# Attention's second run: small uses in a new order, reciprocals made in PSUM, values copied out of PSUM by ScalarE

## The chip, the cores and the metric

The kernel runs on one core of a Trainium2 chip. The metric is the device time of the kernel in microseconds, lower is better. All times here are in microseconds unless marked ns.

## The reference

The whole program is two layers: mixture of experts, attention, mixture of experts, then a channel-mixing stage, a state-space stage and channel mixing again. The change touches only the part of attention behind the projections. Its input is a tensor of 8 batches x 512 tokens x 256 channels, and per batch 16 heads of 64:

```python
q, k, v = (split(q), split(k), split(v))          # (b, 16, 512, 64)
q = _head_rmsnorm(q, q_gamma)
k = _head_rmsnorm(k, k_gamma)
sim = jnp.einsum('bhid,bhjd->bhij', q, k)
sim = jnp.tanh(sim / SOFTCLAMP) * SOFTCLAMP       # SOFTCLAMP = 50
sim = sim * DIM_HEAD ** (-0.5)
attn = jax.nn.softmax(sim, axis=-1)
out = jnp.einsum('bhij,bhjd->bhid', attn, v)
out = out.transpose(0, 2, 1, 3).reshape(b, n, HEADS * DIM_HEAD)
return out @ Wo                                    # added to x outside
```

## The kernel before

`project_heads` (attention's first run) writes queries, keys and values to memory. `attend` (the second run) reads them back. It walks over 8 batches (n), and in each over 8 pairs of heads (p); m is the running number of a pair. The first and the last batch are written out, batches 1 to 6 are a loop. Each engine has a program of its own, and semaphores order them.

A pair is done in two halves, a = 0 and a = 1, of two blocks of 128 keys each. Keys lie on partitions, the 512 queries along the free dimension.

- **TensorE**, per half: the scores of two key blocks for both heads (three products each, since queries and keys are split into a rounded part and a rest), into the two banks of `pS` for each block; then the value matmuls of the half before (`values`, into `pO`, 128 x 512, one bank for a whole pair); then, in most halves, one small use of `px`.
- **ScalarE**, per half: two tanh (L1193, from `pS` into `pr`) and one exponential over both blocks (L1198, in place in `pr`). Ahead of a pair it waits until the values of two pairs back are through (`pv_ready`) and GpSimd has added up the pair that used the same buffer of `pr` (`added`).
- **GpSimd**: per pair three additions over the key blocks into `total` (L1172, L1176).
- **VectorE**: for the next pair it transposes the queries in 32 x 32 blocks into `flat` in PSUM and splits them (`turn_q`, L1079 to L1083), the same for the keys (`turn_k`, L1090 to L1094); it copies `pO` into `raw` (`keep_raw`, L1103), which frees `pO` for the next pair's values; and it does its side of the small uses.
- **SyncE** issues the loads of the pair four ahead, behind `k_turned` and `pv_ready`, and the store of the batch before in slot 7, behind `px_free`.

The small uses share the two banks of `px`, in turn. There are 14 per batch (`USES`):

- `sums` (twice, for pairs 0 to 3 and 4 to 7): 16 matmuls with a column of ones turn `total` into the softmax denominators, 8 rows in one bank (L1247). VectorE makes the reciprocal into `rec` (L1108), rounds it into `rec_both` (L1111), and puts the rest into other rows of `rec_both` (L1113).
- `spread` (8 times, one per pair): one matmul copies a pair's two reciprocal rows to all 128 partitions (L1251), and VectorE multiplies `raw` with it into `o` ("division" here, L1117).
- `out` (4 times, one per 128 tokens): 8 x 2 matmuls with `wo` project all pairs, 256 wide, and VectorE adds the result to `x_all` (L1122). The page counts 512 of these matmuls in all.

A list written out by hand, `later` and `own`, gives each use its slot (pair, half). Uses in `later` belong to the batch before, those in `own` to the batch at hand. Numbered by half (0 to 15): spreads 0 to 3 in halves 0 to 3, `sums` 1 in half 4, nothing in half 5, spreads 4 to 7 in halves 6 to 9, `out` 0 to 3 in halves 10 to 13, `sums` 0 of the batch at hand in half 14, nothing in half 15. TensorE does the use of a half behind that half's value matmuls. VectorE does the one of a = 0 behind `turn_k` of the next pair, and the one of a = 1 in the next pair's round, between `turn_q` and `keep_raw`. Behind the last batch an epilogue does all uses of `later` once more.

Of the kernel before, what the change touches and what calls it, by code (L numbers as in the profile page):

```python
# [5 lines left out]
F32 = mybir.dt.float32  # L6
BF16 = mybir.dt.bfloat16
F32R = mybir.dt.float32r
U32 = mybir.dt.uint32
ALU = mybir.AluOpType  # L10
# [3 lines left out]
P = 128  # L14
# [934 lines left out]
def attend(nc, const, x_all, out_dram, qkv_dram, wo_dram, gamma_dram):  # L949
# [10 lines left out]
    with ExitStack() as ctx:  # L960
# [10 lines left out]
        total = s.sb("total", [P, PAIRS, 2, SEQ])  # L971
        raw = s.sb("raw", [P, PAIRS, SEQ])
        o = s.sb("o", [P, PAIRS, SEQ])
        rec = s.sb("rec", [P, SEQ])
        rec_both = s.sb("rec_both", [P, SEQ], F32R)
        column = s.sb("column", [P, 2, 32])
        second = s.sb("second", [P, 1])
        spread = s.sb("spread", [P, 4, 2, DH], F32R)
# [15 lines left out]
        def row(p, v):  # L994
            return 32 * (2 * (p % 2) + v) + p // 2 % 2


        later = [((0, 0), "spread", 0), ((0, 1), "spread", 1), ((1, 0), "spread", 2), ((1, 1), "spread", 3),
                 ((2, 0), "sums", 1), ((3, 0), "spread", 4), ((3, 1), "spread", 5), ((4, 0), "spread", 6), ((4, 1), "spread", 7),
                 ((5, 0), "out", 0), ((5, 1), "out", 1), ((6, 0), "out", 2), ((6, 1), "out", 3)]  # L1000
        own = [((7, 0), "sums", 0)]

        def use_at(n, slot, half):

            for k, (place, what, which) in enumerate(later + own):
                if place == (slot, half):
                    if isinstance(n, int) and n == 0:
                        return (what, n, which, k - len(later), (k - len(later)) % 2) if k >= len(later) else None
                    return what, (n if k >= len(later) else n - 1), which, USES * n + (k - len(later)), (k - len(later)) % 2
            return None  # L1010

        def epilogue(step):
            for k, (place, what, which) in enumerate(later):
                step(what, BATCH - 1, which, USES * BATCH + (k - len(later)), (k - len(later)) % 2)

        def over_batches(eng, batch):
            batch(0)
# [7 lines left out]
        with nc.Block() as block:  # L1025

            @block.sync
            def _(sp):
                def load_qk(n, p):
                    for c in range(4):  # L1030
                        rows = slice(32 * c, 32 * c + 32)
                        sp.dma_start(qk[rows, p % 4].rearrange("i a (b j) -> i (a b) j", j=32),
                                     qkv_dram[bass.ds(n, 1), p, 0:2, :, rows].rearrange("n a (b i) j -> i (n a b) j", i=32)
                                     ).then_inc(qk_landed[p % 4], 16)

                def load_v(n, p):
                    sp.dma_start(vs[:, p % 4], qkv_dram[bass.ds(n, 1), p, 2].rearrange("n (t p) d -> p (n t) d", p=P)
                                 ).then_inc(v_landed[p % 4], 16)

                def store(n):  # L1040
                    sp.dma_start(out_dram[bass.ds(n * SEQ, SEQ), :].rearrange("(t p) d -> p t d", p=P),
                                 x_all[:, bass.ds(n, 1)].rearrange("p g t d -> p (g t) d")).then_inc(stored, 16)

                def batch(n):
                    for p in range(PAIRS):
                        m = PAIRS * n + p
                        if not (isinstance(n, int) and n == BATCH - 1 and p >= PAIRS - 4):
                            coming = (n, p + 4) if p < 4 else (n + 1, p - 4)
                            wait_at(sp, k_turned, m + 1, ready)
                            load_qk(*coming)  # L1050
                            wait_at(sp, pv_ready, m + 3, ready)
                            load_v(*coming)
                        if p == 7 and not (isinstance(n, int) and n == 0):
                            wait_at(sp, px_free, USES * n + 2, ready)
                            store(n - 1)

                load_qk(0, 0)
                sp.dma_start(gamma[:], gamma_dram).then_inc(landed, 16)
                load_v(0, 0)
                for p in range(1, 4):  # L1060
                    load_qk(0, p)
                    load_v(0, p)
                sp.dma_start(wo[:], wo_dram).then_inc(wo_landed, 16)
                over_batches(sp, batch)
                sp.wait_ge(px_free, USES * BATCH + 2)
                store(BATCH - 1)
                sp.wait_ge(stored, 16 * BATCH)

            @block.vector
            def _(dve):  # L1070
# [23 lines left out]
                    dve.tensor_tensor(kT_lo[:, v, :], flat[:], kT[:, v, :].bitcast(F32), ALU.subtract  # L1094
                                      ).then_inc(k_free, 1)

                def keep_raw(n, p):
                    m = PAIRS * n + p
                    wait_at(dve, pv_ready, m + 3, ready)
                    if not (isinstance(n, int) and n == 0):  # L1100

                        wait_at(dve, divided, m + (1 - PAIRS), ready)
                    dve.tensor_copy(raw[:, p, :], pO[:]).then_inc(raw_kept, 1)  # L1103

                def use(what, n, which, number, bank):
                    wait_at(dve, px_psum, number + 1, ready)
                    if what == "sums":
                        dve.reciprocal(rec[:], px[:, bank, :]).then_inc(rec_made, 1)  # L1108
                        wait_at(dve, rec_made, 2 * n + which + 1, ready)
                        dve.sem_inc(px_free, 1)  # L1110
                        dve.tensor_copy(rec_both[:], rec[:]).then_inc(rec_rounded, 1)  # L1111
                        wait_at(dve, rec_rounded, 2 * n + which + 1, ready)
                        dve.scalar_tensor_tensor(out=rec_both[:], in0=rec_both[:].bitcast(F32), scalar=second[:, 0:1], in1=rec[:],  # L1113
                                                 op0=ALU.mult, op1=ALU.add).then_inc(rec_ready, 1)
                    elif what == "spread":
                        wait_at(dve, raw_kept, PAIRS * n + which + 1, ready)
                        dve.tensor_tensor(o[:, which, :], raw[:, which, :], px[:, bank, :], ALU.mult).then_inc(divided, 1)  # L1117
                        wait_at(dve, divided, PAIRS * n + which + 1, ready)
                        dve.sem_inc(px_free, 1)
                    else:  # L1120
                        x = x_all[:, bass.ds(n, 1), which, :].rearrange("p g d -> p (g d)")
                        dve.tensor_tensor(x, x, px[:, bank, 0:D], ALU.add).then_inc(px_free, 1)  # L1122

                def batch(n):
                    for p in range(PAIRS):
                        coming = None if last_pair(n, p) else (n, p + 1) if p + 1 < PAIRS else (n + 1, 0)
                        if coming:
                            turn_q(*coming)
                        if not (isinstance(n, int) and n == 0 and p == 0):
                            here = use_at(*((n, p - 1, 1) if p else (n - 1, PAIRS - 1, 1)))  # L1130
                            if here:
                                use(*here)
                            keep_raw(*((n, p - 1) if p else (n - 1, PAIRS - 1)))
                        if coming:
                            turn_k(*coming)
                        here = use_at(n, p, 0)
                        if here:
                            use(*here)
# [19 lines left out]
                dve.tensor_scalar(second[:], second[:], -1.0, None, ALU.mult).then_inc(setup, 1)  # L1158
                dve.wait_ge(setup, 4)
                over_batches(dve, batch)  # L1160
                keep_raw(BATCH - 1, PAIRS - 1)
                epilogue(use)

            @block.gpsimd
# [25 lines left out]
            def _(act):  # L1190
# [4 lines left out]
                def exp(m, p, a):  # L1195
                    wait_at(act, tanh_ready, GT * m + (2 * a + 4), ready)
                    keys = pr[:, p % 2, :, 2 * a:2 * a + 2, :]
                    act.activation(keys, keys, ACT.Exp, scale=CLAMP * DH ** -0.5).then_inc(exp_ready, 1)  # L1198

                def batch(n):  # L1200
                    for p in range(PAIRS):
                        m = PAIRS * n + p
                        wait_at(act, pv_ready, m + 1, ready)
                        wait_at(act, added, 3 * m + 3, ready)
                        for a in range(2):
                            tanh(m, p, 2 * a)
                            tanh(m, p, 2 * a + 1)
                            exp(m, p, a)

                act.sem_inc(tanh_ready, 2)  # L1210
                over_batches(act, batch)

            @block.tensor
            def _(pe):
# [22 lines left out]
                        last.then_inc(pv_ready, 1)  # L1237

                def use(what, n, which, number, bank):
                    wait_at(pe, px_free, number + 1, ready)  # L1240
                    if what == "sums":
                        wait_at(pe, added, 3 * PAIRS * n + (12 * which + 18), ready)
# [5 lines left out]
                                                     skip_group_check=True)  # L1248
                    elif what == "spread":
                        wait_at(pe, rec_ready, 2 * n + (which // 4 + 1), ready)  # L1250
                        last = pe.matmul(px[:, bank, :], spread[:, which % 4].rearrange("p v d -> p (v d)"), rec_both[:], start=True, stop=True)  # L1251
                    else:
                        wait_at(pe, divided, PAIRS * n + PAIRS, ready)
                        tokens = slice(which * P, (which + 1) * P)
# [1026 lines left out]
```

## Time and profile before

| | |
|---|---|
| median of 3 runs | 2664.59 (2662.28 to 2668.45) |
| the profiled execution's own time | 2664.69 |
| its span, first to last instruction | 2663.0 |
| first score matmul of attention's second run | 775.1 |
| its last addition to `x_all` starts | 1448.2 |
| TensorE busy, share of the whole span | 2119.7, 80% |
| VectorE | 1616.1, 61% |
| ScalarE | 1189.0, 45% |
| GpSimd | 1154.3, 43% |

The busy times are of the whole program, most of which the change doesn't touch. What counts is the stretch from 775 to 1448. A row of the timeline merges neighbours of one kind (x8: eight instructions); its second number is then the time from the start of the first to the end of the last. What stands in brackets is how long the engine was idle before it, and what it waited for.

### The profile page before, as it was taken

What the parts mean: (1) busy time and instruction counts of PE and PEld (TensorE: products, weight loads), DVE (VectorE), ACT (ScalarE), POOL (GpSimd) and SP (SyncE); (2) the same over time, 40 slices, a digit from 0 to 9 for tenths busy, and PEclk for the clock granted to TensorE, in tenths of its full rate; (3) what the DMA queues carried; (4) which work ended last, traced back from release to release, by engine and by line L of the source; (5) the groups of instructions that cost most, each with busy time, mean ns of one, the idle gap of its engine ahead of it and who ended that gap; (6) DMA issues with size and microseconds to landing.
All of it is one profiled execution on the core that took longest, in us unless ns stands there. A gap on an engine that the chain in (4) does not pass through costs nothing. (4 is left out here: it accounts for less than half of the span.)

```text
span 2663.0 us, 50589 instructions
## 1 busy us (share of the span) xinstructions
PE 2119.7 (80%) x14924; PEld 1484.3 (56%) x14924; DVE 1616.1 (61%) x2431; ACT 1189.0 (45%) x1396; POOL 1154.3 (43%) x712
## 2 busy tenths in 40 slices
PE   4079994999949999999996329996779943999968
PEld 1069993777824444444544129995555522666646
DVE  4933333676647667766674863333764577666667
ACT  2012222666649777776781102221224423666622
POOL 2025442777838667666672014442001121444400
PEclk9579996999979999999998759998889975999989
DMA  4949953666665434444430819983211100000001
GB/s 148 345 147 300 300 145 110 189 193 197 190 153 101 80 72 90 90 79 79 76 67 26 311 61 293 301 261 74 79 37 48 56 24 24 28 28 32 24 28 48
DMA packets 513027, 328.36 MB, mean 123 GB/s; under 512 B 278817, under 2 KB 479905, under 8 KB 500257
## 3 DMA queue, kind: packets, MB, share of 16 engines
q1 hardware_dynamic: 494496, 301.95, 38.8%
q0 software_dynamic: 18432, 25.18, 5.0%
q8 instruction: 53, 0.87, 0.1%
q14 instruction: 46, 0.37, 0.0%
HBM read 230.60 MB, written 100.66 MB: 124 GB/s over the span
## 5 line engine op out<-in xcount | busy, mean ns | idle before, releaser
L1176 POOL TENSOR_TENSOR attn_total<-attn_total,attn_pr 128x1024 f32<-128x1024 f32 x128 | 309.5, 2418 | 146.1 <-ACT attn_pr L1198 137.5
L1193 ACT ACTIVATE attn_pr<-attn_pS 128x1024 f32<-128x1024 f32 x256 | 247.6, 1019 | 173.1 <-PE attn_pS L1220 172.4
L1234 PE MATMUL attn_pO<-attn_pr,attn_vs 128*64 128x512 f32 x1024 | 248.0, 604 | 18.2 <-DVE attn_raw L1103 10.4
L1198 ACT ACTIVATE attn_pr<-attn_pr 128x2048 f32<-128x2048 f32 x128 | 244.9, 1913 | 9.8
L869 POOL TENSOR_TENSOR heads_rn<-heads_ss,const_minus_half 128x16 f32<-128x16 f32 x64 | 208.1, 3264 | 77.2 <-DVE heads_ss L825 76.4
L631 PE MATMUL moe_b_pH<-moe_b_xgT,moe_b_w 128*128 128x128 f32 x1536 | 186.2, 281 | 0.0
L631 PE MATMUL moe_a_pH<-moe_a_xgT,moe_a_w 128*128 128x128 f32 x1536 | 185.0, 280 | 0.0
L631 PEld LDWEIGHTS moe_b_pH<-moe_b_xgT,moe_b_w 128*128 128x128 f32 x1536 | 177.4, 194 | 7.9 <-issue 7.9
L631 PEld LDWEIGHTS moe_a_pH<-moe_a_xgT,moe_a_w 128*128 128x128 f32 x1536 | 176.2, 193 | 7.9 <-issue 7.9
L1172 POOL TENSOR_TENSOR attn_total<-attn_pr 128x1024 f32<-128x1024 f32 x64 | 152.0, 2376 | 60.6 <-ACT attn_pr L1198 60.0
L938 PE MATMUL heads_pc<-heads_w,heads_xT 128*128 128x512 f32 x384 | 153.3, 399 | 8.7 <-DVE heads_xT_lo L818 8.7
L702 DVE TENSOR_TENSOR moe_b_hb<-moe_b_pH,moe_b_b 128x1024 f32<-128x1024 f32 x48 | 58.8, 1225 | 164.1 <-PE moe_b_pH L631 164.1
L702 DVE TENSOR_TENSOR moe_a_hb<-moe_a_pH,moe_a_b 128x1024 f32<-128x1024 f32 x48 | 58.8, 1225 | 163.1 <-PE moe_a_pH L631 163.1
L938 PE MATMUL heads_pc<-heads_w,heads_xT_lo 128*128 128x512 f32 x384 | 153.7, 400 | 0.0
L938 PE MATMUL heads_pc<-heads_w_lo,heads_xT 128*128 128x512 f32 x384 | 153.1, 399 | 0.0
L882 ACT ACTIVATE heads_qkv<-heads_pc 128x512 f32<-128x512 f32 x192 | 113.5, 591 | 84.8 <-PE heads_pc L938 84.7
L1220 PE MATMUL attn_pS<-attn_qT,attn_kT 64*128 64x512 f32 x512 | 116.0, 446 | 35.1 <-DMA attn_wo<-in_wo 33.7
L1234 PEld LDWEIGHTS attn_pO<-attn_pr,attn_vs 128*64 128x64 f32 x1024 | 65.3, 136 | 138.3 <-issue 123.1
L829 DVE TENSOR_TENSOR heads_qkv<-heads_qkv,heads_rn 128x1024 f32<-128x1024 f32 x64 | 78.4, 1225 | 75.2 <-POOL heads_rn L869 75.2
L1256 PE MATMUL attn_px<-attn_wo,attn_o 128*128 128x256 f32 x512 | 120.7, 391 | 3.0 <-DVE attn_o L1117 2.0
L1962 POOL TENSOR_TENSOR mamba_scan_xw<-mamba_xs,mamba_weight 128x512 f32 x32 | 33.5, 1048 | 198.0 <-PE mamba_scan_p_y L2085 158.5
L1256 PEld LDWEIGHTS attn_px<-attn_wo,attn_o 128*128 128x128 f32 x512 | 96.9, 194 | 38.7 <-issue 24.9
(415 smaller groups left out, 4796.2 us busy)
## 6 DMA issues: line engine op xcount, KB each, us to landing
moe_a_w<-in_w SPq DMA_DIRECT2D x48, 1024.0 KB, 6.1
qkv<-heads_qkv SPq DMA_DIRECT2D x96, 512.0 KB, 3.3
moe_b_w<-in_w SPq DMA_DIRECT2D x48, 1024.0 KB, 6.1
attn_qk<-qkv SPq DMA_DIRECT2D x256, 128.0 KB, 3.1
attn_vs<-qkv SPq DMA_DIRECT2D x64, 256.0 KB, 2.9
moe_a_w<-in_w SPq DMA_DIRECT2D x48, 256.0 KB, 8.8
moe_b_w<-in_w SPq DMA_DIRECT2D x48, 256.0 KB, 8.4
all_x<-x SPq DMA_DIRECT2D x16, 512.0 KB, 6.3
```

The costliest lines, as they stand in the source:

```text
L631: last = pe.matmul(pH[:, v, j, :], w1[:, u, c, j * P:(j + 1) * P], xgT[:, v, c, :], start=(c == 0), stop=(c == KC - 1))
L702: dve.tensor_tensor(hb[:, u % 2], pH[:, u % 2], bias, ALU.add).then_inc(h_biased, 1)
L869: pool.tensor_tensor(rn[:, t, a], ss[:, t, a], const.minus_half[:, 0:HEADS], ALU.pow).then_inc(rn_ready, 1)
L882: act.activation(qkv[:, t, j // 2, heads, :], pc[:, j, :].rearrange("p (h d) -> p h d", d=DH), ACT.Copy).then_inc(chunk_kept, 1)
L938: last = pe.matmul(pc[:, j, :], x[:, c, tokens], by[:, c, columns], start=(c == 0 and m == 0), stop=(c == KC - 1 and m == 2))
L1172: pool.tensor_tensor(total[:, p], pr[:, b, :, 0, :], pr[:, b, :, 1, :], ALU.add).then_inc(added, 1)
L1176: pool.tensor_tensor(total[:, p], total[:, p], pr[:, b, :, j, :], ALU.add).then_inc(added, 1)
L1193: act.activation(pr[:, p % 2, :, j, :], pS[:, j % 2], ACT.Tanh).then_inc(tanh_ready, 1)
L1198: act.activation(keys, keys, ACT.Exp, scale=CLAMP * DH ** -0.5).then_inc(exp_ready, 1)
L1220: last = pe.matmul(pS[:, j % 2, v, :], keys[rows, p % 2, j * P:(j + 1) * P], queries[rows, p % 2, :], start=(k == 0), stop=(k == 2))
L1234: last = pe.matmul(pO[rows, :], vs[:, p % 4, j, rows], pr[:, p % 2, v, j, :], start=(j == 0), stop=(j == GT - 1))
L1256: last = pe.matmul(px[:, bank, 0:D], o[:, p, tokens], wo[:, p, :], start=(p == 0), stop=(p == PAIRS - 1))
```

## The change

Four edits in `attend`:

1. One list, `order`, replaces `later` and `own`; its last field says whether the use belongs to the batch before. By half: spreads 1 and 2 in halves 0 and 1, `sums` 1 in 2, spread 3 in 3, nothing in 4, spreads 4 to 7 in 5 to 8, `out` 0 to 2 in 9 to 11, `sums` 0 of the batch at hand in 12, `out` 3 in 13, nothing in 14, spread 0 of the batch at hand in 15. The first of its own batch in time is number 0 (`FIRST_USE`). Where a use doesn't exist (batch 0 has no batch before, the epilogue no batch behind), a placeholder `"none"` counts the semaphores on.
2. The reciprocal is written over the sums in `px`; `rec` is gone. `rec_both` gets two slices, one for each group of four pairs. `px_free` is raised after the last of the three steps, not after the first.
3. `keep_raw` moves from VectorE to ScalarE, as an activation with Copy, behind the first exponential of the next pair, ahead of its third tanh.
4. The store waits for a `px_free` that is two higher.

```diff
-        rec = s.sb("rec", [P, SEQ])
-        rec_both = s.sb("rec_both", [P, SEQ], F32R)
+        rec_both = s.sb("rec_both", [P, 2, SEQ], F32R)
...
+        order = [((0, 0), "spread", 1, 1), ((0, 1), "spread", 2, 1), ((1, 0), "sums", 1, 1), ((1, 1), "spread", 3, 1),
+                 ((2, 1), "spread", 4, 1), ((3, 0), "spread", 5, 1), ((3, 1), "spread", 6, 1), ((4, 0), "spread", 7, 1),
+                 ((4, 1), "out", 0, 1), ((5, 0), "out", 1, 1), ((5, 1), "out", 2, 1), ((6, 0), "sums", 0, 0),
+                 ((6, 1), "out", 3, 1), ((7, 1), "spread", 0, 0)]
+        FIRST_USE = 11
...
         def epilogue(step):
+            for k, (place, what, which, old) in enumerate(order[:FIRST_USE + 2]):
+                step(what if old else "none", BATCH - 1, which, USES * BATCH + (k - FIRST_USE), (k - FIRST_USE) % 2)
...
-                            wait_at(sp, px_free, USES * n + 2, ready)
+                            wait_at(sp, px_free, USES * n + 4, ready)
...
-                def keep_raw(n, p):
-                    m = PAIRS * n + p
-                    wait_at(dve, pv_ready, m + 3, ready)
-                    if not (isinstance(n, int) and n == 0):
-                        wait_at(dve, divided, m + (1 - PAIRS), ready)
-                    dve.tensor_copy(raw[:, p, :], pO[:]).then_inc(raw_kept, 1)
...
                     wait_at(dve, px_psum, number + 1, ready)
-                    if what == "sums":
-                        dve.reciprocal(rec[:], px[:, bank, :]).then_inc(rec_made, 1)
+                    if what == "none":
+                        dve.wait_ge(px_free, number + 2)
+                        dve.sem_inc(px_free, 1)
+                    elif what == "sums":
+                        rec, both = px[:, bank, :], rec_both[:, which, :]
+                        dve.reciprocal(rec, rec).then_inc(rec_made, 1)
                         wait_at(dve, rec_made, 2 * n + which + 1, ready)
+                        dve.tensor_copy(both, rec).then_inc(rec_rounded, 1)
+                        wait_at(dve, rec_rounded, 2 * n + which + 1, ready)
+                        dve.scalar_tensor_tensor(out=both, in0=both.bitcast(F32), scalar=second[:, 0:1], in1=rec,
+                                                 op0=ALU.mult, op1=ALU.add).then_inc(rec_ready, 1)
+                        wait_at(dve, rec_ready, 2 * n + which + 1, ready)
                         dve.sem_inc(px_free, 1)
-                        dve.tensor_copy(rec_both[:], rec[:]).then_inc(rec_rounded, 1)
-                        wait_at(dve, rec_rounded, 2 * n + which + 1, ready)
-                        dve.scalar_tensor_tensor(out=rec_both[:], in0=rec_both[:].bitcast(F32), scalar=second[:, 0:1], in1=rec[:],
-                                                 op0=ALU.mult, op1=ALU.add).then_inc(rec_ready, 1)
...
+                def keep_raw(n, p):
+                    m = PAIRS * n + p
+                    wait_at(act, pv_ready, m + 3, ready)
+                    if not (isinstance(n, int) and n == 0):
+                        wait_at(act, divided, m + (1 - PAIRS), ready)
+                    act.activation(raw[:, p, :], pO[:], ACT.Copy).then_inc(raw_kept, 1)
...
                             tanh(m, p, 2 * a + 1)
                             exp(m, p, a)
+                            if not a and not (isinstance(n, int) and m == 0):
+                                keep_raw(*((n, p - 1) if p else (n - 1, PAIRS - 1)))
...
+                    if what == "none":
+                        pe.wait_ge(px_psum, number)
+                        pe.sem_inc(px_psum, 1)
+                        return
                     wait_at(pe, px_free, number + 1, ready)
...
-                        last = pe.matmul(px[:, bank, :], spread[:, which % 4].rearrange("p v d -> p (v d)"), rec_both[:], start=True, stop=True)
+                        last = pe.matmul(px[:, bank, :], spread[:, which % 4].rearrange("p v d -> p (v d)"), rec_both[:, which // 4, :], start=True, stop=True)
```

## Rows read from the trace of the kernel before

**Rows 1.** Busy time per engine in one stretch (PE, PEld, DVE, ACT, POOL; clock, DMA).

```profile
1020.00:1100.00 80.00, 74.80 (x410) 38.63 (x410) 55.69 (x71) 58.41 (x46) 54.59 (x24) 1.00 0.41 79
```

**Rows 2.** Waits in the whole stage: waiting, releaser, total us, times, longest.

```profile
PE attn_px L1251 <- DVE attn_rec_both L1113: 21.7, 13, 4.9
...
PE attn_pO L1234 <- DVE attn_raw L1103: 10.4, 12, 0.9
...
PE attn_px L1256 <- DVE attn_o L1117: 2.0, 6, 0.3
```

**Rows 3.** Timeline of TensorE in one loop batch: start, duration, instruction, idle before.

```profile
1090.17 0.47 PE L1251 MATMUL attn_px<-attn_rec_both,attn_spread 128*128 128x512 f32 x1 [1.31 <-DVE attn_rec_both L1113]
...
1099.47 0.51 PE L1220 MATMUL attn_pS<-attn_qT,attn_kT 64*128 64x512 f32 x2
...
1103.43 0.51 PE L1220 MATMUL attn_pS<-attn_qT,attn_kT 64*128 64x512 f32 x2
...
1108.75 0.50 PE L1220 MATMUL attn_pS<-attn_qT,attn_kT 64*128 64x512 f32 x2
...
1110.34 1.94 PE L1234 MATMUL attn_pO<-attn_pr,attn_vs 128*64 128x512 f32 x8
1112.21 0.50 PE L1220 MATMUL attn_pS<-attn_qT,attn_kT 64*128 64x512 f32 x2
...
1138.12 0.50 PE L1220 MATMUL attn_pS<-attn_qT,attn_kT 64*128 64x512 f32 x2
...
1145.23 0.50 PE L1220 MATMUL attn_pS<-attn_qT,attn_kT 64*128 64x512 f32 x2
...
1173.15 0.47 PE L1251 MATMUL attn_px<-attn_rec_both,attn_spread 128*128 128x512 f32 x1 [1.30 <-DVE attn_rec_both L1113]
```

**Rows 4.** Timeline of ScalarE in the same batch, one half.

```profile
1109.81 1.94 ACT L1193 ACTIVATE attn_pr<-attn_pS 128x1024 f32<-128x1024 f32 x2 [1.37 <-PE attn_pS L1220]
1111.84 1.92 ACT L1198 ACTIVATE attn_pr<-attn_pr 128x2048 f32<-128x2048 f32 x1
1113.66 1.92 ACT L1193 ACTIVATE attn_pr<-attn_pS 128x1024 f32<-128x1024 f32 x2
```

**Rows 5.** Timeline of ScalarE in batch 0, tanh of two halves in turn.

```profile
827.50 1.92 ACT L1193 ACTIVATE attn_pr<-attn_pS 128x1024 f32<-128x1024 f32 x2
...
831.27 1.92 ACT L1193 ACTIVATE attn_pr<-attn_pS 128x1024 f32<-128x1024 f32 x2
```

**Rows 6.** Timeline of ScalarE in attention's first run (L882 is a copy).

```profile
563.91 1.07 ACT L888 ACTIVATE heads_sq<-heads_qkv 128x1024 f32<-128x1024 f32 x1 [0.27 <-ACT heads_qkv L882]
564.88 0.57 ACT L882 ACTIVATE heads_qkv<-heads_pc 128x512 f32<-128x512 f32 x1
```

**Rows 7.** Groups of ScalarE's instructions, whole run: count, busy us, mean ns.

```profile
L1198 ACT ACT_TABLE_LOAD x1 | 1.3, 1283 | 0.0
```

**Rows 8.** Two lines of VectorE: min/median/max ns, first and last start.

```profile
L1113 DVE SCALAR_TENSOR_TENSOR attn_rec_both<-attn_rec_both,attn_second,attn_rec x16: 750/2658/2897, 840.1 to 1426.3; 128x512 fp32r<-128x512 f32 x16
...
L1083 DVE SCALAR_TENSOR_TENSOR attn_qT_lo<-attn_flat,attn_scale,attn_qT x64: 750/751/753, 760.1 to 1386.8; 128x512 fp32r<-128x512 f32 x64
```

**Rows 9.** Timeline of VectorE in the same loop batch.

```profile
1096.46 0.73 DVE L1079 STREAM_TRANSPOSE attn_flat<-attn_qk 128x512 f32<-128x512 f32 x1 [0.67 <-issue]
...
1098.82 0.68 DVE L1117 TENSOR_TENSOR attn_o<-attn_raw,attn_px 128x512 f32<-128x512 f32 x1
1099.99 0.69 DVE L1103 COPY attn_raw<-attn_pO 128x512 f32<-128x512 f32 x1 [0.49 <-DVE attn_o L1117]
...
1110.52 3.35 DVE L1108 RECIPROCAL attn_rec<-attn_px 128x512 f32<-128x512 f32 x1
1114.00 0.43 DVE L1111 CAST attn_rec_both<-attn_rec 128x512 fp32r<-128x512 f32 x1
1114.54 2.65 DVE L1113 SCALAR_TENSOR_TENSOR attn_rec_both<-attn_rec_both,attn_second,attn_rec 128x512 fp32r<-128x512 f32 x1
```

**Rows 10.** Timeline of VectorE in the epilogue, an addition to the output.

```profile
1444.76 0.42 DVE L1122 TENSOR_TENSOR all_x<-all_x,attn_px 128x256 f32<-128x256 f32 x1 [3.03 <-PE attn_px L1256]
```

More of the change, by code:

```diff
@@ L995, in row @@
             return 32 * (2 * (p % 2) + v) + p // 2 % 2
[L998 to L1001, printed above, removed]
+        order = [((0, 0), "spread", 1, 1), ((0, 1), "spread", 2, 1), ((1, 0), "sums", 1, 1), ((1, 1), "spread", 3, 1),
[3 more added lines that the diff above has]
+        FIRST_USE = 11
         def use_at(n, slot, half):
-            for k, (place, what, which) in enumerate(later + own):
+            for k, (place, what, which, old) in enumerate(order):
                 if place == (slot, half):
-                    if isinstance(n, int) and n == 0:
-                        return (what, n, which, k - len(later), (k - len(later)) % 2) if k >= len(later) else None
-                    return what, (n if k >= len(later) else n - 1), which, USES * n + (k - len(later)), (k - len(later)) % 2
+                    number = USES * n + (k - FIRST_USE)
+                    if isinstance(n, int) and n == 0 and old:
+                        return ("none", n, which, number, (k - FIRST_USE) % 2) if k > FIRST_USE else None
+                    return what, (n - 1 if old else n), which, number, (k - FIRST_USE) % 2
             return None
         def epilogue(step):
-            for k, (place, what, which) in enumerate(later):
-                step(what, BATCH - 1, which, USES * BATCH + (k - len(later)), (k - len(later)) % 2)
+            for k, (place, what, which, old) in enumerate(order[:FIRST_USE + 2]):
+                step(what if old else "none", BATCH - 1, which, USES * BATCH + (k - FIRST_USE), (k - FIRST_USE) % 2)
         def over_batches(eng, batch):
@@ L1064, in _ @@
                 over_batches(sp, batch)
-                sp.wait_ge(px_free, USES * BATCH + 2)
+                sp.wait_ge(px_free, USES * BATCH + 4)
                 store(BATCH - 1)
@@ L1132, in batch @@
                                 use(*here)
-                            keep_raw(*((n, p - 1) if p else (n - 1, PAIRS - 1)))
                         if coming:
@@ L1160, in _ @@
                 over_batches(dve, batch)
-                keep_raw(BATCH - 1, PAIRS - 1)
+                use(*use_at(BATCH - 1, PAIRS - 1, 1))
                 epilogue(use)
@@ L1208, in batch @@
                             exp(m, p, a)
+                            if not a and not (isinstance(n, int) and m == 0):
+                                keep_raw(*((n, p - 1) if p else (n - 1, PAIRS - 1)))
                 act.sem_inc(tanh_ready, 2)
                 over_batches(act, batch)
+                keep_raw(BATCH - 1, PAIRS - 1)
             @block.tensor
```

## The prediction

> **What bounds the kernel now.** The change touches one stage, the second run of attention (scores, softmax, values, output projection; some 670 of 2663 us). I read first the busy time in a stretch inside it: in 80 us TensorE is busy 74.8, VectorE 55.7, ScalarE 58.4, GpSimd 54.6, at the full granted clock [rows 1]. TensorE paces the stage, so only its idle time and its own work can be gained or lost. The list of waits names that idle time [rows 2]: 21.7 us for the rounded reciprocals, 10.4 for the copy of values out of PSUM, 2.0 for the division. All three are VectorE being late.
>
> Then the timeline of one batch, engine by engine. A batch is 16 halves of pairs, numbered 0 to 15, pair 0 being halves 0 and 1. From one half's first score matmul to the next's TensorE takes 3.46 us with no small use (1108.75 to 1112.21), 3.96 with a spread, 5.32 with sums, 7.11 with an output block [rows 3]. A batch holds 8 spreads, 2 sums, 4 blocks and 2 empty halves: 8 x 3.96 + 2 x 5.32 + 4 x 7.11 + 2 x 3.46 = 77.7. The period is 1173.15 - 1090.17 = 83.0 [rows 3]. So VectorE's lateness costs 5.3 us in each batch.
>
> ScalarE's timeline holds the danger. Its first tanh starts 1.06 after the half's first score matmul, the exponential 2.03 later, what follows can start 1.82 after that: 3.85 per half [rows 3, 4]. In batch 0, where no old uses exist, ScalarE runs without a gap at 3.77 per half [rows 5]. Against TensorE's 3.46 to 3.96 there is almost no room, except in the halves with sums or blocks.
>
> **The change part by part.**
>
> *The copy of values leaves VectorE.* 64 copies of 0.69, one per pair [rows 9]; VectorE gets some 0.6 per pair back. That ends the 10.4 us of waits for it.
>
> *The copy arrives on ScalarE.* Nearest row: a PSUM to SBUF copy of 128x512 there takes 0.57 [rows 6]; neighbours overlap by 0.10 (1111.84 + 1.92 against 1113.66, rows 4), so it uses about 0.48 of the engine. It stands between a pair's first exponential and its third tanh, and TensorE's next value matmuls wait for both it and the exponential. Its own inputs are ready: the previous pair's value matmuls end 1.59 + 1.87 = 3.46 after the half's start [rows 3], the exponential at 1.06 + 2.03 + 1.92 = 5.01. A pair takes ScalarE 7.70 + 0.48 = 8.18, and TensorE with two spreads 7.92. The value matmuls of a half come 1.6 after the start of the next half. I follow both stretches without blocks from the last half where ScalarE was idle, with 0.1 for a semaphore:
> - From half 14 (empty) over 15 and 0 to the copy in half 0. TensorE wants it at 3.46 + 2 x 3.96 + 1.6 = 12.98. ScalarE: 1.06 + 2 x 3.85 + 0.48 to half 0's tanh, 2.03 + 1.82 + 0.57 to the copy's end, 0.1: 13.76. Lost 0.78; the sums in half 2 absorb what is left.
> - From half 4 (empty) to the copy in half 8; the first block is in half 9. TensorE: 3.46 + 4 x 3.96 + 1.6 = 20.90. ScalarE: 1.06 + 4 x 3.85 + 2 x 0.48 + 4.42 + 0.1 = 21.94. Lost 1.04.
>
> Together 1.8 per batch, seven times from batch 1 on: 12.5. In batch 0 ScalarE is saturated, so the six copies ahead of half 13 cost their full 0.48; the sums, now in half 12, hold it for another 0.6 (1.87 + 1.86 + 1.06 = 4.8 on TensorE between two tanh groups, against 3.77 + 0.48 on ScalarE): 3.5. Below, nothing may be lost outside batch 0, if each half has more slack than my arithmetic; above, the copy takes 0.57 plus the 0.27 that ScalarE idles when it waits for its own predecessor [rows 6], 0.84. I take 0.48, as no wait of the copy is for something late.
>
> A rule speaks against this part. The Trainium skill (ScalarE: Activation LUTs, Rules for kernel authors) sends simple elementwise work to VectorE, as faster per element. For this shape the trace disagrees, 0.57 against 0.69 [rows 6, 9]. Were ScalarE no faster than 0.69, 0.59 net, 41 exposed copies would pay 0.11 more each and the time be 2654.
>
> *Reciprocals in PSUM.* Reciprocal: 3.48 from start to the next start [rows 9], its input lies in PSUM already; for a PSUM destination the nearest row is the transpose, which writes PSUM in 0.73 [rows 9]; cost 0, at most 0.1. Cast: 0.43 now, from PSUM 0.69 like the copy, +0.26. Last step (scalar_tensor_tensor): median 2.66, at best 0.75, at most 2.90 [rows 8]: slow where GpSimd's additions run beside it. The same operation with one operand in PSUM takes 0.75 in the median of 64, beside the same additions [rows 8]. Bounds 0.75 and 2.9; I take 0.75, which is the like row. Chain: 3.48 + 0.80 + 0.75 in place of 3.48 + 0.54 + 2.65. The Trainium skill (GPSIMD Engine Reference, Specifications) says that GpSimd's SBUF interfaces are shared with VectorE and contend with its instructions of two SBUF inputs; rows 8 agree.
>
> *The bank is held longer.* It comes free after the last step, and VectorE waits there for its own result, 0.49 as after a division (1098.82 + 0.68 to 1099.99, rows 9). Behind it stand the transposes of pair 3. From the start of half 3: 0.2 + 3.48 + 0.80 + 0.75 + 0.49 for the chain, 2.36 for the queries, 1.17 for a division, 2.3 for the keys: 11.55. TensorE wants the keys at 3.96 + 3.46 + 3.96 = 11.38, plus what ScalarE has made it lose by then. It just fits: cost 0, at most 0.3 per batch. Behind sums 0 (half 12) stand a block and an empty half; 4 us are spare.
>
> *New order.* The first user of a chain comes later: sums 1 in half 2, with half 3's spread reading the other slice of rec_both, and its own first spread in half 5; sums 0 in half 12, spread in half 15. That ends the 21.7 less the 4.9 of the tail, the longest of that wait [rows 2]. The sums of pairs 4 to 7 move from half 4 to half 2: the old batch's last exponential ends 1.1 into the new one, the matmuls come at 11.4, between them GpSimd has two additions: free. SP's store waits for two more uses, and nothing stands behind it that is urgent; its DMAs are the same.
>
> *Tail.* Half 14 is empty instead of 5.32 long, but ScalarE paces it: -1.0. Cast +0.3. The placeholder for sums 0 puts the last two blocks in one bank, so the last waits for the add before it, 0.42 [rows 10] and some 0.2 of signalling: +0.6. Five divisions follow the chain instead of four, the first while TensorE makes the next spread. Net 0.
>
> **Sum.** Idle time removed: 16.8 + 10.4 + 2.0 = 29.2, and 5.3 - 29.2/6 = 0.4 in each of six loop batches that rows 2 do not name, 2.4: together 31.6. Lost on ScalarE 12.5 + 3.5. Net gain 15.6. The profiled execution took 2664.7 (span 2663.0), the median of the runs is 2664.6, practically the same: 2664.7 - 15.6 = **2649**.
>
> **Rivals.**
> - *The copy is hidden.* Only batch 0 pays: 31.6 - 3.5 = 28, 2637. Against it stands 8.18 over 7.92 along five halves. 0.08.
> - *The copy costs up to 0.84.* 35 copies in the stretches and 6 in batch 0 pay up to 0.36 more: 14.8, 2664. At 0.7 the gain is 7. 0.14, of which 0.05 within 0.2%.
> - *The other side: ScalarE becomes a worse bound than VectorE was.* Same place, exponential, copy, third tanh; if the copy's two waits, for values and for the old division, show a latency of their own. From 15.6/41 + 0.48 = 0.86 per copy on there is no gain; with one more 0.27, 1.11, the run takes 2675. Against: both semaphores are long satisfied. 0.04.
> - *The copy reloads the activation table*: two loads of 1.28 [rows 7] per pair on a full ScalarE, 164 us, 2813. Against: the stage has one load for all its tanh and exponentials [rows 7]. 0.02. The Trainium skill (ScalarE: Activation LUTs, Table sets: the hidden batching unit) says that copy is in every set; no row here shows it for this one.
> - *GpSimd still slows the last step*: that part does nothing. The chain is 2.0 longer, keys of pair 3 come at 13.5, TensorE waits 2 in each of seven batches: gain 1 to 2, 2663. Against: the 64 like rows. 0.04.
> - *Part of the gain is handed back* at pair 3's keys (0.3 per batch) or in late halves that I count as recovered: gain 6 to 10, 2657. 0.08.
>
> My forecast keeps 0.60; its own range is 2645 to 2653. Within 0.2% (5.3 us, about what a measurement can tell from no change): 0.05 + 0.04 = 0.09. Slower: 0.04 + 0.02 = 0.06. Faster: 0.85. The range 2640 to 2660 reaches toward the hidden copy and takes in one of up to 0.75.
>
> **What the profile would show.** The last reciprocal step at 0.75 in all 16; TensorE's waits for reciprocals down to the tail's; a period near 79.5 (77.7 + 1.8); ScalarE without a gap over halves 14 to 1 and 4 to 8; TensorE waiting up to 0.8 for the copy in the half behind an even one; batch 0 some 3.5 longer; no table load in the loop. The prediction is wrong if the copy uses more than 0.7 of ScalarE, or the last step stays above 2 us.

## The result, and the profile after

The changed kernel takes 2648.29 us (median of 5 runs, 2647.33 to 2654.19), against 2664.59 before. The ratio is 0.9952, 95% interval 0.9939 to 0.9965: faster by 16.3 us, where 15.6 and 2649 were forecast. A later set of runs of the same kernel gave 0.9950 (0.9936 to 0.9964).

The profiled execution took 2653.04, only 11.7 less than that of before. Inside it, attention's second run (first score matmul to the start of the last addition to `x_all`) went from 673.1 (775.1 to 1448.2) to 657.9 (775.3 to 1433.2), 15.2 less. The rest lies in the state-space stage, which the change doesn't touch: its first scan product on GpSimd starts 18.2 earlier than before, its last only 13.3. I therefore read every kernel below by the length of this stage in its own trace ("stage"), beside the ratio of its times. Two executions of the changed kernel gave a stage of 657.9 and 656.9, so 1 us is what such a length can tell; that 1 us lies in the end of the stage, shown below.

The same 80 us as [rows 1]:

```profile
1020.00:1100.00 80.00, 78.11 (x430) 39.67 (x428) 51.28 (x67) 65.05 (x57) 57.47 (x25) 1.00 0.44 85
```

TensorE is busy 78.1 instead of 74.8; VectorE has lost work, ScalarE gained it. The waits of the stage, against [rows 2]:

```profile
PE attn_pO L1244 <- ACT attn_raw L1205: 17.5, 41, 0.8
...
PE attn_px L1265 <- DVEq L1114: 4.7, 1, 4.7
PE attn_pO L1244 <- ACT attn_pr L1197: 4.6, 8, 2.3
...
PE attn_px L1261 <- POOL attn_total L1175: 2.4, 1, 2.4
```

The reciprocals are waited for once, in the tail. The copy, now on ScalarE, is waited for 41 times, the 35 + 6 places that the prediction listed. GpSimd appears as a new releaser, once. Groups of instructions (count, busy us, mean ns, idle before):

```profile
L1205 ACT ACTIVATE attn_raw<-attn_pO 128x512 f32<-128x512 f32 x64 | 37.0, 578 | 2.0 <-PE attn_pO L1244 2.0
L1111 DVE SCALAR_TENSOR_TENSOR attn_rec_both<-attn_rec_both,attn_second,attn_px 128x512 fp32r<-128x512 f32 x16 | 12.0, 747 | 1.4
L1109 DVE CAST attn_rec_both<-attn_px 128x512 fp32r<-128x512 f32 x16 | 11.1, 692 | 1.4
```

TensorE in a loop batch, against [rows 3]: half 3, its successor one batch later, and between them the five value matmuls that waited.

```profile
1093.38 0.50 PE L1230 MATMUL attn_pS<-attn_qT,attn_kT 64*128 64x512 f32 x2
...
1102.91 1.94 PE L1244 MATMUL attn_pO<-attn_pr,attn_vs 128*64 128x512 f32 x8 [0.53 <-ACT attn_raw L1205]
...
1111.06 1.94 PE L1244 MATMUL attn_pO<-attn_pr,attn_vs 128*64 128x512 f32 x8 [0.21 <-ACT attn_raw L1205]
...
1119.21 1.94 PE L1244 MATMUL attn_pO<-attn_pr,attn_vs 128*64 128x512 f32 x8 [0.30 <-ACT attn_raw L1205]
...
1157.00 1.94 PE L1244 MATMUL attn_pO<-attn_pr,attn_vs 128*64 128x512 f32 x8 [0.53 <-ACT attn_raw L1205]
...
1165.15 1.94 PE L1244 MATMUL attn_pO<-attn_pr,attn_vs 128*64 128x512 f32 x8 [0.29 <-ACT attn_raw L1205]
...
1172.76 0.50 PE L1230 MATMUL attn_pS<-attn_qT,attn_kT 64*128 64x512 f32 x2
```

The period is 1172.76 - 1093.38 = 79.4, forecast 79.5. The waits fall in halves 5, 7, 9 (1.04 together) and 15, 1 (0.82); forecast were 1.04 and 0.78. ScalarE at the first of them, against [rows 4], and then in batch 0, against [rows 5]:

```profile
1100.37 1.92 ACT L1197 ACTIVATE attn_pr<-attn_pr 128x2048 f32<-128x2048 f32 x1
1102.19 0.58 ACT L1205 ACTIVATE attn_raw<-attn_pO 128x512 f32<-128x512 f32 x1
1102.67 1.94 ACT L1192 ACTIVATE attn_pr<-attn_pS 128x1024 f32<-128x1024 f32 x2
...
831.25 1.94 ACT L1192 ACTIVATE attn_pr<-attn_pS 128x1024 f32<-128x1024 f32 x2 [0.53 <-PE attn_pS L1230]
```

The copy uses 0.48 of the engine (1102.19 to 1102.67), with no gap on either side. In batch 0 the tanh group that began at 827.50 begins at 831.25: 3.75 later, 0.2 of it from the later start of the stage, so 3.5 as forecast. By the first tanh of batch 1 (839.95 before, 843.07 after) only 2.9 is left, since the kernel before holds ScalarE for its own sums one half later, in half 14.

The end of the stage:

```profile
1398.49 4.79 POOL L1175 TENSOR_TENSOR attn_total<-attn_total,attn_pr 128x1024 f32<-128x1024 f32 x2 [1.90 <-ACT attn_pr L1197]
...
1403.43 3.34 PE L1261 MATMUL attn_px<-attn_total,attn_column 128*32 128x512 f32 x16 [2.35 <-POOL attn_total L1175]
...
1406.83 3.37 DVE L1107 RECIPROCAL attn_px<-attn_px 128x512 f32<-128x512 f32 x1 [4.37 <-PE attn_px L1261]
...
1428.98 0.42 DVE L1122 TENSOR_TENSOR all_x<-all_x,attn_px 128x256 f32<-128x256 f32 x1 [3.03 <-PE attn_px L1270]
...
1429.46 3.72 PE L1270 MATMUL attn_px<-attn_wo,attn_o 128*128 128x256 f32 x16 [0.51 <-DVEq L1104]
...
1433.22 0.42 DVE L1122 TENSOR_TENSOR all_x<-all_x,attn_px 128x256 f32<-128x256 f32 x1 [3.81 <-PE attn_px L1270]
```

GpSimd's last addition ends at 1403.28, 16.65 earlier than before (1419.93); from there to the last addition to `x_all` it takes 29.94 instead of 28.29. Here 1.65 was given back. TensorE's wait of 2.35 is no part of it, as it ends with that addition. The parts are the 16 sums matmuls, which take 3.34 where they took 1.92 before, and the fifth division (0.55 more between the first spread and the first block, 4.91 against 4.36); the other differences come to -0.3. The windows show TensorE's granted clock (third column from the end) at 0.57 over the sums matmuls, about the lower of its two levels, 1.2 GHz.

```profile
1403.40:1406.80 3.40, 3.37 (x17) 0.78 (x17) 0.00 (x0) 0.00 (x0) 0.00 (x0) 0.57 0.00 0
```

The same matmuls in the kernel before, and in the second execution of the changed kernel:

```profile
1420.32 1.92 PE L1247 MATMUL attn_px<-attn_total,attn_column 128*32 128x512 f32 x16 [0.41 <-DVEq L1119]
...
1403.74 1.92 PE L1261 MATMUL attn_px<-attn_total,attn_column 128*32 128x512 f32 x16 [2.35 <-POOL attn_total L1175]
```

So the same program, after the same wait, has the slow clock in one execution and not in the other. In the second the tail takes 29.0, and only 0.7 is given back: the slow clock there is not a cost that every execution pays.

### The profile page after: what moved, and what is told of

It is laid out like the page before. It is cut to its first block and busy times, and to the rows that moved or that the text cites. A ratio compares the mean times of both kernels' runs of the same rounds, so it can differ in the third digit from the quotient of the medians.

```text
span 2651.3 us, 50617 instructions
## 1 busy us (share of the span) xinstructions
PE 2126.6 (80%) x14924; PEld 1485.5 (56%) x14924; DVE 1559.9 (59%) x2367; ACT 1215.6 (46%) x1460; POOL 1148.7 (43%) x712
## 5 line engine op out<-in xcount | busy, mean ns | idle before, releaser
L1244 PE MATMUL attn_pO<-attn_pr,attn_vs 128*64 128x512 f32 x1024 | 247.9, 604 | 22.1 <-ACT attn_raw L1205 17.5
L882 ACT ACTIVATE heads_qkv<-heads_pc 128x512 f32<-128x512 f32 x192 | 113.8, 593 | 85.5 <-PE heads_pc L938 85.4
```

Of the source, the lines that this page charges most:

```text
L882: act.activation(qkv[:, t, j // 2, heads, :], pc[:, j, :].rearrange("p (h d) -> p h d", d=DH), ACT.Copy).then_inc(chunk_kept, 1)
L1244: last = pe.matmul(pO[rows, :], vs[:, p % 4, j, rows], pr[:, p % 2, v, j, :], start=(j == 0), stop=(j == GT - 1))
```

## The experiments

Each row is one kernel; O, P and C are the new order, the reciprocals in PSUM, and the copy on ScalarE.

| kernel | parts | ratio to before (95%) | stage |
|---|---|---|---|
| before | none | 1 | 673.1 |
| order_only | O | 1.0019 (1.0008 to 1.0030) | 674.2 |
| psum_only | P | 0.9958 (0.9944 to 0.9972) | 664.9 |
| order_and_psum | O, P | 0.9991 (0.9979 to 1.0003) | 671.4 |
| copy_only | C | 0.9926 (0.9901 to 0.9950) | 653.4 |
| order_and_copy | O, C | 0.9946 (0.9930 to 0.9963) | 656.7 |
| psum_and_copy | P, C | 0.9903 (0.9888 to 0.9919) | 651.9 |
| the changed kernel, two executions | O, P, C | 0.9952, 0.9950 | 657.9, 656.9 |
| copy_twice | O, P, C and 64 more copies | 1.0004 (0.9995 to 1.0014) | 678.1 |
| slot_two | O, P, 7 of 64 copies on ScalarE | 0.9931 (0.9914 to 0.9947) | 656.5 |
| shared | O, P, 28 of 64 | 0.9890 (0.9875 to 0.9905) | 650.3 |
| shared_old_order | P, 35 of 64 | 0.9899 (0.9883 to 0.9916) | 651.8 |

**The copy back on VectorE (order_and_psum).** My theory: the new order and the PSUM operand cure VectorE, and the copy on ScalarE is only a cost.

```diff
-                            if not a and not (isinstance(n, int) and m == 0):
-                                keep_raw(*((n, p - 1) if p else (n - 1, PAIRS - 1)))
```

(on ScalarE; the same call and `keep_raw` with `dve.tensor_copy` back on VectorE, ahead of the next `turn_k`)

> The changed kernel with the copy of values back on VectorE, between the half-1 use and the transposes of the keys, in all 64 pairs. Nothing else differs. Theory (VectorE's lateness was worth some 31 us, and the copy on ScalarE gives half of it back): ScalarE's losses go (1.8 per batch, 3.5 in batch 0), VectorE pays instead behind the chain of sums 1, where the copy of pair 1 comes at 0.2+5.0+0.5+2.4+1.2+0.7 = 10.0 after half 3's start and TensorE wants it at 9.0: 1.0 to 1.1 per batch. Period 78.7, attention's second run about 648 us (673.1 before, 657.9 after), total about 2640: FASTER than the changed kernel. Rival (the move of the copy is what gains): the 10.4 us of waits for the copy come back and the run is slower than the changed kernel, second run 665 or more.

It missed by more than 20 us: nearly all of the gain is gone. VectorE, then TensorE, at the sums of a loop batch (half 3 starts at 1100.49):

```profile
1101.87 3.35 DVE L1115 RECIPROCAL attn_px<-attn_px 128x512 f32<-128x512 f32 x1
...
1111.06 0.69 DVE L1106 COPY attn_raw<-attn_pO 128x512 f32<-128x512 f32 x1 [0.49 <-DVE attn_o L1125]
```

```profile
1111.90 3.51 PE L1243 MATMUL attn_pO<-attn_pr,attn_vs 128*64 128x512 f32 x8 [2.40 <-DVE attn_raw L1106]
```

The chain starts 1.38 behind the half's start, not 0.2: VectorE arrives at the sums with a backlog. What is late next is the copy. TensorE waits 2.40 for it, and its eight value matmuls then take 3.51 instead of 1.94. The windows before, during and after those matmuls show the clock at 1.00, 0.54, 1.00:

```profile
1104.00:1109.40 5.40, 5.40 (x35) 2.71 (x33) 4.31 (x6) 5.31 (x5) 3.41 (x2) 1.00 0.05 11
1111.90:1115.40 3.50, 3.50 (x9) 0.89 (x9) 2.86 (x5) 1.33 (x1) 2.99 (x2) 0.54 0.46 72
1115.40:1120.00 4.60, 4.60 (x25) 2.14 (x26) 2.20 (x4) 3.06 (x3) 2.91 (x2) 1.00 0.00 0
```

So one late copy costs 2.4 + 1.6 = 4.0 a batch, and the period is 81.9 against 79.4. The copy's move is no mere cost; it may be the whole gain.

**The parts alone.** copy_only is the old kernel with `keep_raw` on ScalarE:

```diff
-                    dve.tensor_copy(raw[:, p, :], pO[:]).then_inc(raw_kept, 1)
+                    act.activation(raw[:, p, :], pO[:], ACT.Copy).then_inc(raw_kept, 1)
```

> The kernel before with only the copy moved to ScalarE. Theory: waits for the copy go, VectorE's backlog ahead of each chain goes too (some 1 us per chain), ScalarE loses 1.3 to 1.4 per batch and 3.4 in batch 0. Period 79.5 to 80.3, second run 655 to 660. Rival (order and PSUM carry the gain): the waits for the rounded reciprocals stay at 21 us and ScalarE's losses come on top, second run 670 or more.

Stage 653.4, period 78.9: better than the whole change, and a little better than the theory's 79.5 and 655. Neither the order nor PSUM was needed to end the waits for the reciprocals: only the tail's is left.

```profile
PE attn_pO L1235 <- ACT attn_raw L1196: 13.3, 34, 0.8
...
PE attn_px L1252 <- DVE attn_rec_both L1105: 4.9, 1, 4.9
```

And the last step is fast, though both of its tensors lie in SBUF as before:

```profile
1002.02 0.75 DVE L1105 SCALAR_TENSOR_TENSOR attn_rec_both<-attn_rec_both,attn_second,attn_rec 128x512 fp32r<-128x512 f32 x1
...
1003.13 4.91 POOL L1166 TENSOR_TENSOR attn_total<-attn_total,attn_pr 128x1024 f32<-128x1024 f32 x2 [2.99 <-ACT attn_pr L1188]
```

It ends before GpSimd's addition begins. In the kernel before, in batch 0 and in a loop batch:

```profile
840.06 0.75 DVE L1113 SCALAR_TENSOR_TENSOR attn_rec_both<-attn_rec_both,attn_second,attn_rec 128x512 fp32r<-128x512 f32 x1
840.12 5.39 POOL L1176 TENSOR_TENSOR attn_total<-attn_total,attn_pr 128x1024 f32<-128x1024 f32 x2 [1.50 <-ACT attn_pr L1198]
...
1114.10 5.34 POOL L1176 TENSOR_TENSOR attn_total<-attn_total,attn_pr 128x1024 f32<-128x1024 f32 x2 [2.02 <-ACT attn_pr L1198]
```

In batch 0 the step started 0.06 ahead of an addition and took 0.75; in the loop it started 0.44 behind one (1114.54) and took 2.65 [rows 9]. In the chain of the other sums it starts only 0.04 behind one:

```profile
1004.13 5.16 POOL L1176 TENSOR_TENSOR attn_total<-attn_total,attn_pr 128x1024 f32<-128x1024 f32 x2 [2.98 <-ACT attn_pr L1198]
1004.17 2.87 DVE L1113 SCALAR_TENSOR_TENSOR attn_rec_both<-attn_rec_both,attn_second,attn_rec 128x512 fp32r<-128x512 f32 x1
```

With VectorE relieved, the chain starts 0.20 after the sums' half instead of 1.77 (1110.52 - 1108.75), and the two no longer meet.

psum_only, the old order and VectorE's copy, with the three steps from `px`:

```diff
-                        dve.reciprocal(rec[:], px[:, bank, :]).then_inc(rec_made, 1)
+                        rec, both = px[:, bank, :], rec_both[:]
+                        dve.reciprocal(rec, rec).then_inc(rec_made, 1)
```

> The kernel before with only the reciprocals made in PSUM (one slice of rec_both, old order, copy on VectorE). Theory: last step 0.75 instead of 2.66, each chain 1.0 to 1.2 shorter for what stands behind it, copy of values still behind the chain: each chain saves about 1.0 us, period 80.9, second run 659. Rival (GpSimd still slows the last step): last step above 2 us, second run 672 or more.

Here the meeting does take place, and the PSUM operand pays:

```profile
1112.69 4.90 POOL L1177 TENSOR_TENSOR attn_total<-attn_total,attn_pr 128x1024 f32<-128x1024 f32 x2 [2.02 <-ACT attn_pr L1199]
1113.34 0.75 DVE L1112 SCALAR_TENSOR_TENSOR attn_rec_both<-attn_rec_both,attn_second,attn_px 128x512 fp32r<-128x512 f32 x1
```

The step is not slowed, and the pair of additions is not stretched either (4.90 against 5.34). That is worth 8.2 us of the stage. The waits for the reciprocals end here too, except the tail's; but the copies behind the chains are later than before, 1.5 and 1.7 per batch:

```profile
PE attn_pO L1235 <- DVE attn_raw L1102: 19.2, 13, 1.7
```

They were 10.4 [rows 2]. So the last step came as the theory had it, but the period is 81.5 and the stage 664.9, not 80.9 and 659.

order_only, the list alone with two slices of `rec_both` and the reciprocal in `rec`:

> The kernel before with only the new order (two slices of rec_both, since the order needs them; reciprocals in SBUF, bank freed after the first step, copy on VectorE). Theory: the waits of the spreads go, but behind the chain of sums 1 the copy of pair 1 comes at 11.1 after half 3's start where TensorE wants it at 9.0: 2.1 per batch; behind sums 0 nothing. Period 79.8, second run 654. Rival (the order only moves the wait): period 82 or more, second run 668 or more.

The theory was right that the waits for the reciprocals go, and wrong in what the copy behind them costs. The rival was right in the time: the order only moves the wait. The waits of the stage:

```profile
PE attn_pO L1242 <- DVE attn_raw L1107: 21.7, 7, 3.5
...
PE attn_px L1263 <- DVE attn_rec_both L1120: 4.5, 1, 4.5
```

The last step is still slow (mean 2341 ns), and the copy comes 3.5 late where the theory had 2.1:

```profile
1028.82 1.94 PE L1242 MATMUL attn_pO<-attn_pr,attn_vs 128*64 128x512 f32 x8 [3.53 <-DVE attn_raw L1107]
```

**Pairs of parts.** psum_and_copy keeps the old lists, order_and_copy the old buffer `rec`.

> The changed kernel with the old order of uses and one slice of rec_both: reciprocals in PSUM and copy on ScalarE stay. Theory: the shorter chain (5.0) then ends before the next spread is wanted (6.9 behind the sums) without any new order; ScalarE loses 1.35 per batch instead of 1.8. Period 79.1, second run 652 to 655, a few us faster than the changed kernel. Rival (the order is needed): waits for reciprocals of 0.5 or more per chain, second run 662 or more.

> The changed kernel with the reciprocals back in SBUF (tile rec, bank freed after the first step; two slices and the new order stay). What it tells: whether making them in PSUM is worth anything once the copy is off VectorE. Theory formed from the run with the copy alone, whose last step took 0.75 in all 16 with both operands in SBUF: the last step is slow only where it meets one of GpSimd's additions, and with the copy gone it starts before GpSimd does. Then the last step is 0.75 in nearly all 16, second run 656 to 659, the same as the changed kernel. Rival (PSUM is what makes it fast, as I predicted): last step above 2 us in the loop, keys of pair 3 late by 1 to 2 per batch, second run 663 or more.

Both came as expected. With the copy on ScalarE, PSUM adds 1.5 under the old order (653.4 to 651.9, little more than such lengths can tell) and nothing under the new one (656.7 against 657.9 and 656.9; the last step is 752 ns in SBUF):

```profile
L1112 DVE SCALAR_TENSOR_TENSOR attn_rec_both<-attn_rec_both,attn_second,attn_rec 128x512 fp32r<-128x512 f32 x16 | 12.0, 752 | 1.5
```

The new order costs 5 to 6 on top of the other two, and the traces say where. It exposes five copies per batch instead of four (41 waits, 17.5 us; psum_and_copy has 34 and 13.6), 3.9. And from GpSimd's last addition to the last to `x_all` it takes 29.0 to 29.9, psum_and_copy 27.6: 1.4, or 2.4 with the slow clock.

**The copy's price doubled (copy_twice).** Each copy has a twin ahead of it, which writes to a buffer that nothing reads.

```diff
+                    act.activation(spare[:], pO[:], ACT.Copy)
```

> The changed kernel, and ScalarE makes the copy of values twice, first into a tile that nobody reads (one more wait, on its own long-finished copy), then as it should. Theory: 41 of the 64 copies are exposed, each at the pitch of 0.48 to 0.58: +20 to +24, second run 678 to 682. Rival (the copy lies beside idle time of ScalarE): +5 or less.

```profile
PE attn_pO L1248 <- ACT attn_raw L1209: 38.0, 41, 1.3
```

The wait grows from 17.5 to 38.0 over the same 41 places, 0.50 each; the stage by 20.2 to 21.2. This is the forecast's central term, 0.48 per exposed copy, measured, and it shows that only exposed copies cost.

**Less on ScalarE (slot_two, shared, shared_old_order).** `on_act` sends a copy to ScalarE or leaves it on VectorE; slot_two has `p in (2,)`, shared_old_order `(2, 3, 5, 6, 7)` with the old lists.

```diff
+        def on_act(n, p):
+            return p in (1, 2, 5, 6) and not (isinstance(n, int) and n == 0)
```

> The changed kernel, but the copy of values is on ScalarE only in slots 1, 2, 5 and 6 of batches 1 to 7, where sums or output blocks give ScalarE idle time or VectorE is behind a chain; elsewhere and in batch 0 it is on VectorE. Theory: ScalarE then loses nothing from half 14 to 2 and 0.1 over halves 4 to 8, batch 0 pays nothing, VectorE's chain is as in the changed kernel. Period 77.9, second run about 642, total about 2634. Rival (VectorE is still too full for any copy): waits of 0.5 to 1 for VectorE's copies or for keys in each batch, second run 650 or more.

> The kernel with order and PSUM but the copy on VectorE (second run 671.4), with one copy per batch, that of pair 1 in slot 2, given to ScalarE in batches 1 to 7. Theory: that run lost 2.4 us waiting for just this copy, behind the chain of sums 1, and another 1.6 because TensorE's clock fell for the matmuls that came next; without it the period falls from 81.9 to some 79 (keys of pair 3 late by about 1), no matmul at half clock in the loop, second run 652 to 655. Rival (VectorE is too full everywhere, the wait only shows there): the wait goes to the next copies, second run 665 or more.

> The kernel before with reciprocals in PSUM and the old order, copy on ScalarE only in slots 2, 3, 5, 6 and 7 of batches 1 to 7, else on VectorE. Theory (the old order has room behind each chain: an empty half, and the copy is late only in slots 2 and 3): ScalarE loses 0.4 in slot 3 and nothing else, VectorE nothing, batch 0 nothing; period 78.2, the shorter tail of the old order, second run 645 to 648, faster than all others. Rival (VectorE's copies in slots 0, 1 and 4 come late): waits for them of 0.5 and more, second run 651 or more.

slot_two moves only the one copy that stands behind the chain of sums 1: seven copies bring the stage from 671.4 to 656.5, 15 us. VectorE still starts each loop batch's chains 1.37 behind the half's start, so it wasn't this backlog itself that cost the 15 us, but the one copy that came late behind the chain, with the slow clock after it: no value matmuls of the loop are slow here. The stage is just above the theory's 652 to 655, the period 79.8. What is late then is pair 3's keys, by 1.2 a batch where the theory had about 1:

```profile
PE attn_pS L1243 <- DVE attn_kT_lo L1100: 7.1, 6, 1.2
```

shared has the lowest ratio and the shortest stage, 2637.46 against 2665.50 of the kernel before on its chip; its interval overlaps those of shared_old_order and psum_and_copy, so which of the three is fastest is not shown. It leaves batch 0 and the straight stretches to VectorE:

```profile
PE attn_pO L1257 <- ACT attn_raw L1219: 3.7, 7, 0.5
```

Waits for ScalarE's copy fall from 17.5 to 3.7. The gain over the whole change is 7 of the stage, half of what I had expected: the period is 78.7, not 77.9. Slot 2's copy is still waited for, 0.5 a batch where the theory had 0.1, and another 0.45 a batch stands in the list of waits without a releaser. shared_old_order was to combine this with the better order and did not gain (651.8; the rival, 651 or more, was right): in each loop batch one copy on VectorE is late by 0.5 and one on ScalarE by 0.35, and the waits for divisions, 2.0, are back. The best split under the old order stays open.

The changed kernel was run once more beside these:

> The changed kernel itself, on the chip of the shared one. Both theories: as before, ratio to the kernel before 0.994 to 0.9965, second run 657.9.

It gave 0.9950 and the stage of 656.9.

## Why the prediction was right, and which of its steps were not

*Idle time removed, 31.6.* Right for VectorE's waits: of the 34.1 in [rows 2] only the tail's is left. But the prediction divided the credit wrongly. It gave the end of the reciprocal waits to the new order and to PSUM, and 10.4 to the copy's move. In the runs each of the three parts ends the reciprocal waits in the loop by itself, and what counts is what comes late instead. Under the order alone that is the copy, 21.7, so nothing is gained (674.2); under PSUM alone the copy too, 19.2; once the copies have left VectorE, nothing of VectorE's is late, and the chain starts 0.20 behind the half instead of 1.37 to 1.77 (copy_only). The sum came out because it counts each idle time once, whichever part removes it.

*The copy on ScalarE, 12.5 + 3.5.* Right in place, and nearly in size: 0.48 of pitch, 41 exposed copies, 1.86 instead of 1.8 per batch, 3.5 in batch 0 up to half 13 (2.9 at its end). The waits name 17.5, of which some 2 were waits for ScalarE's exponential before (6.8 then, 4.6 now). copy_twice confirms the price. A copy no faster than VectorE's 0.69 would have given 2654; it took 0.578. The Trainium skill (ScalarE: Activation LUTs, Rules for kernel authors) sends simple elementwise work to VectorE as faster per element; the trace does not agree for this fp32 copy out of PSUM.

*The last step at 0.75 by its like row.* The number was right and the mechanism holds (psum_only), but "slow where GpSimd's additions run beside it" should have been "slow where an addition is already running when it starts". Batch 0's 750 ns, the minimum in [rows 8], was the hint. So the rival in which GpSimd still slows the step (2663) could not come about here: order_and_copy keeps both operands in SBUF and lost nothing. The Trainium skill (GPSIMD Engine Reference, Specifications) tells of such contention of instructions with two SBUF inputs, and the collisions here agree where the addition is first: 2.65 to 2.90 with two SBUF inputs, 0.75 with one in PSUM.

*The bank held longer, 0.* Right: no wait for pair 3's keys appears after. It appears in slot_two, at 1.2 a batch, where seven of eight copies are still VectorE's.

*New order, free.* Wrong: 3 to 6 us. Ending the chain's hurry had no value left, and the straight stretches became one exposed copy longer per batch. I compared the order with the kernel before and never with the old order plus the other two parts.

*Tail, 0.* It gave back 1.65 in one execution and 0.7 in the other. I priced the last block's wait at 0.6 (it was 0.51), put the fifth division at nothing (it added 0.55), and had no term for the slower clock over the sums matmuls, 1.4, which only the first execution shows. Even so the stage as a whole missed by only 0.4, 15.2 against 15.6.

The theory of the first experiment, which fell, had left out that VectorE, with the copies still on it, starts the chain 1.38 late, and the clock after a wait.

## What to carry to other kernels

An instruction that is slow beside another engine may need only an earlier start: before giving it another operand or place, find out why it starts late. Where the engine that is behind can give work to one that is full, count the places where the receiver has no slack: that count times the pitch is the price, and moving mostly the copies outside them can gain more than moving all (22.8 of the stage in shared, 15.2 to 16.2 in the changed kernel). Price each part of a change against the kernel with the other parts in it: here one carried more than the whole gain and another cost a third of it.

## What the runs showed of the hardware

- **After a short wait TensorE's clock can be near half for what follows.** In order_and_psum six waits of 2.4 for the copy were each followed by value matmuls of 3.49 to 3.63 instead of 1.94; in psum_only eleven waits of 1.5 to 1.7 were all followed by 1.94. But of six waits of 3.5 in order_only three were followed by 1.94 and three by 3.54 to 3.68, and the tail's wait of 2.35 was followed by 3.34 in one execution of the changed kernel and by 1.92 in the other. The length of the wait alone doesn't decide it, and what does no run here shows.
- **A collision costs both engines, and who starts first matters.** In the kernel before and order_only, VectorE's step took 2.65 to 2.66 where it started 0.41 to 0.46 behind an addition, 2.86 to 2.90 where it started 0.02 to 0.04 behind one, and 0.75 in the five places where it started 0.05 to 0.07 ahead. The pair of additions took 5.33 to 5.37, 5.13 to 5.17 and 5.36 to 5.41 in these three kinds of meeting, 4.8 to 4.9 otherwise. The slow times are near an estimate in which the step waits out the first addition of the pair (2.38) and then runs for 0.75: 2.7 at 0.44 behind, 3.1 at 0.04 behind, against 2.65 and 2.87. With the step's operand in PSUM (psum_only) neither was slowed.
